# Maxima of a later half quad dealt over the key tiles by weight, in a four-block transformer on Trainium2

## What was changed

Each task kind gets a weight (in microseconds), and a key tile the sum of its other tasks' weights and 1.6. The maxima of a half quad go to the same stretch of key tiles as before, but as many to each as its share of the sum of the weights; before, each key tile had the same number. The turn stays in the stretch's last key tile. "sums" and "outs" are entered ahead of the maxima, so that their weights count.

```diff
--- before.py
+++ after.py
@@ -549,6 +549,9 @@
 
 
 
+    TILE_WORK = 1.6
+    WORK = dict(qk=1.75, v=2.0, var=1.5, recip=0.0, spread=1.05, sums=1.0, outs=1.05)
+
     def __init__(self, norm, queries):
         self.norm = norm
         self.few = queries < SEQ
@@ -594,17 +597,23 @@
                 else:
                     at = start - 1 if i < 1 else start + (TPB - lead) * i // len(p[n])
                 (beside[at] if at >= 0 else opening).append(t)
-        shift = [[] for _ in range(self.parts * TPB)]
-        for g in range(1, self.parts):
-            seq = self.maxima(g)
-            for i, t in enumerate(seq):
-                ahead = lead if g > 1 else 1
-                at = (g - 1) * TPB - ahead + (TPB - lead + ahead) * i // len(seq)
-                (shift[at] if at >= 0 else opening).append(t)
         for g in range(self.parts):
             for kind, at in (("sums", (g + 1) * TPB + 1), ("outs", (g + 1) * TPB + 2)):
                 beside += [[] for _ in range(at + 1 - len(beside))]
                 beside[at].append((kind, g, 0))
+        shift = [[] for _ in range(self.parts * TPB)]
+        work = [self.TILE_WORK + sum(self.WORK[t[0]] for t in now) for now in beside]
+        for g in range(1, self.parts):
+            seq = self.maxima(g)
+            ahead = lead if g > 1 else 1
+            first, end = (g - 1) * TPB - ahead, g * TPB - lead
+            took = [work[at] if at >= 0 else self.TILE_WORK for at in range(first, end)]
+            k = 0
+            for at in range(first, end):
+                upto = len(seq) if at == end - 1 else round(self.n_max * sum(took[:at + 1 - first]) / sum(took))
+                for t in seq[k:upto]:
+                    (shift[at] if at >= 0 else opening).append(t)
+                k = upto
         self.opening = [self.task(*t) for t in opening]
         self.ring, self.opened = RING, dict(self.last_in)
         n_steps = self.parts * TPB
```

## What the kernel has to compute

```python
qkv = h @ W_qkv + b_qkv
qkv = qkv.reshape(b, l, 3, H, D)
q, k, v = (qkv[:, :, 0], qkv[:, :, 1], qkv[:, :, 2])
scale = D ** (-0.5)
scores = jnp.einsum('blhd,bmhd->bhlm', q * scale, k)
attn = jax.nn.softmax(scores, axis=-1)
o = jnp.einsum('bhlm,bmhd->blhd', attn, v).reshape(b, l, c)
return o @ W_proj + b_proj
```

## Baseline

| what | value |
|---|---|
| time, median of 3 runs | 1460.22 us (1455.48 to 1474.17) |
| the profiled execution's own time | 1465.64 us |
| its span, slowest core | 1463.9 us (cores 1443.1 to 1463.9) |
| mean granted TensorE clock, core 0 | 0.855 |
| TensorE matmul busy | 1248.2 us (85%) |
| VectorE busy | 834.5 us (57%) |
| ScalarE busy | 629.2 us (43%) |
| reductions for the maxima out of `psM` (L1045) | x520, 330.5 us, 684 ns each |
| exponentials (L910) | x320, 284.9 us |

### Its profile

One profiled execution on the slowest core, in us unless ns is written; L12 is line 12 of the kernel. 1 busy time (PEld: TensorE's weight loads), 2 busy tenths in 40 slices (PEclk: granted clock), 3 DMA queues, 4 the chain that ended last, 5 costly groups with the idle time before them and its releaser, 6 DMA issues. The chain is left out here.

```text
span 1463.9 us, 20335 instructions; the slowest of 8 cores (1443.1 to 1463.9 us)
## 1 busy us (share of the span) xinstructions
PE 1248.2 (85%) x7485; PEld 821.4 (56%) x7485; DVE 834.5 (57%) x1912; ACT 629.2 (43%) x943; POOL 257.9 (18%) x183
## 2 busy tenths in 40 slices
PE   7999878989999778988899588999999668879885
PEld 5666555334433567878799565444443247755445
DVE  5665585767584455565533735757578082453634
ACT  2211152656567232323233433656566523344563
POOL 1000050000100216324200410101010021066222
PEclk9955588999999778989899877988999879978797
DMA  6261002122020332020000011111110211012220
GB/s 150 69 148 66 1 12 50 23 56 51 9 54 1 106 125 89 22 85 1 1 1 0 1 30 28 37 23 33 25 40 20 53 62 65 1 30 56 54 98 9
DMA packets 20934, 65.29 MB, mean 45 GB/s; under 512 B 6952, under 2 KB 11032, under 8 KB 18916
## 3 DMA queue, kind: packets, MB, share of 16 engines
q1 hardware_dynamic: 18532, 60.45, 15.0%
q0 software_dynamic: 2304, 3.54, 1.1%
HBM read 42.55 MB, written 0.33 MB: 29 GB/s over the span
## 5 line engine op out<-in xcount | busy, mean ns | idle before, releaser
L1045 DVE TENSOR_REDUCE a_stats<-a_psM 128x1 f32<-128x512 f32 x520 | 330.5, 684 | 121.9 <-PE a_psM L1172 108.4
L910 ACT ACTIVATE a_shared<-a_psS 128x1024 f32<-128x1024 f32 (+1 forms) x320 | 284.9, 938 | 182.2 <-PE a_psS L1198 181.0
L1687 DVE TENSOR_TENSOR g_gl<-g_g,g_gh 128x512 fp32r<-128x512 f32 (+1 forms) x99 | 80.1, 811 | 188.6 <-ACT g_g L1655 186.3
L1172 PE MATMUL a_psM<-a_kh,a_qz 64*128 64x512 f32 x469 | 172.9, 492 | 15.8 <-DVE a_stats L1045 4.1
L1212 PE MATMUL a_psO<-a_shared,a_v 128*32 128x512 f32 (+1 forms) x1280 | 168.4, 600 | 0.8 <-ACT a_shared L910 0.7
L1198 PE MATMUL a_psS<-a_qr,a_kr 55*128 55x512 f32 (+1 forms) x640 | 153.9, 432 | 8.5 <-ACT a_shared L910 3.3
L1172 PEld LDWEIGHTS a_psM<-a_kh,a_qz 64*128 64x128 f32 x469 | 71.9, 196 | 155.9 <-DVE a_stats L1045 122.3
L1198 PEld LDWEIGHTS a_psS<-a_qr,a_kr 55*128 55x128 f32 x640 | 84.2, 201 | 42.8 <-ACT a_shared L910 24.4
L1654 ACT ACTIVATE g_gh<-g_psU,f_b1e 128x512 fp32r<-128x512 f32 (+1 forms) x63 | 41.5, 658 | 124.3 <-PE g_psU L1716 124.2
L1731 PE MATMUL g_psA<-f_W2H,g_gh 128*128 128x288 f32 x234 | 71.7, 306 | 16.2 <-DVE g_gl L1687 9.2
L452 PE MATMUL r_psF<-ident 128*128 128x128 f32 x258 | 74.2, 445 | 0.0
(11 more groups left out here) (316 smaller groups left out, 2441.1 us busy)
## 6 DMA issues: line engine op xcount, KB each, us to landing
r_wc<-in_w_cond SPq DMA_DIRECT2D x6, 1741.5 KB
f_raw<-in_w SPq DMA_DIRECT2D x5, 1728.0 KB, 9.9
f_raw<-in_w SPq DMA_DIRECT2D x6, 1296.0 KB, 12.0
room<-in_wqkv SPq DMA_DIRECT2D x3, 2304.0 KB, 9.8
a_qr<-a_qh SPq DMA_DIRECT2D x64, 72.0 KB
a_kr<-a_kh SPq DMA_DIRECT2D x64, 72.0 KB
a_qz<-a_qh SPq DMA_DIRECT2D x64, 36.0 KB
a_qr<-a_ql SPq DMA_DIRECT2D x32, 72.0 KB
```

The source lines that it names most:

```text
L910: act.activation(probs[kt % 2][:, 2 * pr:2 * pr + 2, :], psS[:, 2 * pr:2 * pr + 2, 0:QW], ACT.Exp, scale=SCALE).then_inc(ex, 1)
L1045: r = dve.tensor_reduce(mx[:, h * TPW + t, c:c + 1], ps, AX, ALU.max)
L1172: r = pe.matmul(ps, qz[n % 2][rows, h % 2, t * P:(t + 1) * P], kh[unit % 2][rows, keys], start=True, stop=True)
L1687: dve.tensor_tensor(gl[:, g % GS, :], g32[:, g % GS, :], gh[:, g % GS, :].bitcast(F32), ALU.subtract).then_inc(glow, 1)
```

## Timing with the edit

The edit cost 2.9% of the run time.

The kernel with the change takes 1509.24 us, the median of 4 runs (1506.95 to 1512.78), against 1467.2 us of the kernel before in its 4 runs (1455.48 to 1484.72). Some runs of either kernel show a die at a lower clock and are some per cent longer, so all ratios here are taken over the other runs. The ratio is 1.0294, with a 95% interval from 1.0244 to 1.0345: slower by almost 3%, and outside the range of the prediction.

The account below looks back on a forecast made before the run. VectorE was taken to bound key tiles without other tasks, TensorE those with a projection. A net 5 us from idle tiles plus 3 us from the clock made 8 us, so 1452 us, 8 times in 10 between 1435 and 1466 us.

Parts of the forecast that it names:

- a key tile without other tasks: Key tile bound by VectorE: four maxima become 2.3, 2.70 us falls to an estimated 2.2 us, saving 0.5 us.
- a full key tile pays only for the added matmuls: Full key tile: TensorE does 1.7 more matmuls at about 0.19 us each, 0.3 us per idle tile relieved.
- half quads without projections stay bound by VectorE's total and gain nothing: Half quads without projections: VectorE's total remains the limit, so no gain.
- a steadier TensorE would hold its clock better: TensorE's clock: steadier work may hold it better in places, put at 3 us gained.
- the sum: Whole kernel: 5 us from idle tiles in some six half quads plus 3 us from the clock, 8 us.
- The way to the other side: Full tiles, 6.4 maxima: TensorE stands at a full bank; 1 us in some 20 tiles gives about 1475 us.

## Looking back

### Why the prediction was wrong

The prediction was 1452 us, a gain of 8 us; the kernel with the change takes 1509.24 us. Attention runs in key tiles: in each, TensorE makes scores, ScalarE takes their exponentials, and TensorE weighs the values with them. Between these, TensorE works through a list of other tasks (a maximum for a later half quad, a projection, the scaling of the half quad before), each of which needs a bank of a ring of three in PSUM. The list is cut into thirds, one behind the first scores, one behind the second scores, one behind the weighing.

The main cause of the slowdown is order more than load: the new counts moved tasks across these cuts, so that TensorE stands at a task whose bank or data are not ready, with the weighing or the next scores behind it in its queue. It shows in two places.

In the first layer, 23.2 us, most of it in half quads with projections (18.4 us): in a key tile with a projection and the scaling, the added maxima bring the third task behind the projection, which needs its PSUM bank, ahead of the weighing. ScalarE empties that bank only behind the next key tile's exponentials. TensorE waits 1.85 to 2.05 us in each such key tile, and the two kinds (with the first and with the second step of the scaling) grow from 5.8 and 5.9 us to 8.3 and 11.2 us. With ScalarE's copy moved ahead of the second exponential, and counts and order of the tasks left alone, the layer took 231.6 instead of 249.3 us: 17.7 us came back, some 3 us of it in key tiles that had waited so before the change too. With VectorE's reductions about halved instead, the waits stayed at 1.85 to 2.04 us and these key tiles at 7.9 and 10.6 us.

In the last layer, 17.0 us: the last maximum comes to stand straight ahead of the turn, the transposition that needs all maxima reduced, and TensorE's wait at the second and third turn goes from 0.51 to 1.07 us (at the first it was 1.08 us before the change too). With the turn moved one key tile on, and the new counts kept, 14.6 us came back; with the old deal in this layer alone, 16.8 us.

The clock is part of both. In the key tiles of attention it shows two levels, 1.00 and 0.50 of full speed. In the first layer a core spends 48.9 us at half clock in the mean, 18.3 us before the change. On one core TensorE waited 2.04 us, until 331.59 us, and the clock fell to 0.50 at 333.6 us; pairs of a projection's matmuls then start 0.85 us apart, where they took 0.47 us before. The Trainium skill, "TensorE: Matmul & The Clock Gate", Part 1, says of this that "the default state is throttled, and activity releases the throttle", with 1.2 and 2.4 GHz as the two states. This trace agrees, by its two levels and by their order after the waits.

In the last layer the mean clock is 0.59 after and 0.83 before, and most of the loss is this. At full clock the turn's key tile is longer by 1.6 us, but at half clock a plain key tile takes 2.2 instead of 1.5 us. Both kernels begin the layer at half clock; full clock came back 15.6 to 22.2 us behind its first exponential on every core before, and after the change at 45.4 to 46.0 us on five cores, at 74.8 and 75.0 us on two, and on one at 18.9 us. Six cores were at full clock in a turn's key tile, and on four of them it fell again within 2.4 us of the turn.

Point by point:

- That a key tile without other tasks would go from 2.70 us to about 2.2 us, since VectorE has less to reduce, was right: 2.13 us.
- That a full key tile pays only for the added matmuls, 0.3 us for each idle key tile relieved, was the step that failed. It was priced by TensorE's throughput in a window that was busy 3.00 of 3 us (the next window, in the same key tile, was busy 2.62). The measured price is 2.5 and 5.3 us in each pair of key tiles. A full engine said nothing of the slack in the order behind it: the list before let a projection's bank be needed only after the weighing, and two more maxima used that up.
- That half quads without projections stay bound by VectorE's total and gain nothing was wrong in sign. They lost 5.0 us over four half quads in the first layer: their plain key tiles gained up to 0.57 us each, but the two with the scaling went from 3.7 to 5.1 and 5.3 us. With reductions about half as long these come to 4.3 us, so here VectorE's reductions bind; that the ring of three banks has a part in it is not shown.
- That a steadier TensorE would hold its clock better, put at 3 of the 8 us without a row for it, was the wrong way round, as above.
- The last layer was not in the sum, and no reason was given. Its counts change by one or two maxima a key tile, and it cost 17.0 us.
- The way to the other side that the prediction named, TensorE standing at a full bank with scores behind it, is the right kind of event. It was laid to VectorE's reductions and sized at 1 us a key tile; in the costly key tiles the engine waited for was ScalarE, and the fall of the clock came on top.

What stays open:

- The second layer's 5.4 us, which no run took alone. Its half quads 2 and 4, which start with spreads, gained (41.1 to 37.8 us and 38.2 to 36.4 us); the half quads 1, 3, 5 and 6 lost 10.8 us together.
- The clock's share of the first layer. TensorE's waits for ScalarE's copies there came to 12.3 us in the mean of the cores, 4.2 us before the change, so the bare wait is 8.1 of the 23.2 us. But the short reductions, with the same waits, brought the time at half clock down to 33.3 us, so the row of maxima has a part in the clock too.
- The order without the added maxima. With a wait of 1.06 and 1.03 us put into these key tiles of the kernel before, the first layer grew by 4.9 us only, and the kernel's time (1467.24 us) did not move beyond its interval.
- Why the clock came back so late in the last layer. The first turn of that layer waited 1.08 us before the change too, and the clock came back all the same; no run tells which of the later waits decides.
- Whether the two mends add up: no run took them together.

### What to carry to other kernels

When tasks are moved between steps of a schedule with fixed insertion points and a short ring of buffers, read the order before the load: for each task, which buffer does it need, who frees it, and what of that engine's own queue stands ahead of the freeing. A balance of totals does not see that a consumer with much idle time frees a buffer late because its work is queued behind something else. And put a task that needs a fresh result of another engine a full step behind its producer; here waits of 1 to 2 us of TensorE cost twice, once as the wait and once as the clock behind it.

### What was not expected of the hardware

In the last layer the clock stayed at half for 75 us of one core's key tiles, though TensorE is shown busy 74.69 of 78.90 us, at a mean clock of 0.53. Before, the same core was busy 53.99 of 57.20 us at 0.84, the same share within 1%. At half clock the same matmuls are shown longer (0.79 instead of 0.50 us for one of a maximum), so the busy share hides it and only the granted clock tells.

And the same wait was followed by a fall on some cores and not on others: with the earlier copy, the two full key tiles of the third half quad took 6.1 and 7.6 us on four cores at clock 1.00, and 7.3 and 8.6 us on the other four at a mean of about 0.80, a mix of 1.00 and 0.50.

A third level of the clock, 0.81, stands in the stretch between the first two layers on some cores of some executions: on two of the kernel before, on none after the change, on four with the earlier copy, for some 140 us each. These cores were 11 to 12 us slower there than the others, as much as some of the effects looked for.
